# Forming the low halves of three graph layers on VectorE, straight from PSUM

## The chip, the cores and the metric

The kernel runs on one core of one Trainium2 chip. The metric is device time of one execution in microseconds (us); lower is better. The same program is run three times and the median is given.

## The reference

The input is `x` of 64 graphs x 128 nodes x 256 features, with an adjacency matrix of 128 x 128 per graph. Four blocks follow each other, each as `x = x + block(layernorm(x))`:

```
1  attention:  w_i = q_i . (adj @ k)_i / 16,  x += softmax(w over the 128 nodes) * v
2  dense experts: gate = softmax(x Wg + b), threshold, renormalise;  x += sum_e gate_e (x W_e + b_e), 8 experts of 256x256
3  graph layers: s = adj @ (h W_l) + b_l, three times, relu after the first two;  x += s
4  routed experts: 2048 tokens (16 graphs), top 2 of 8 experts, x += sum_k w_k gelu(x w1_e) w2_e
```

All of it is float32. The change is in block 3.

## The kernel before, in words

Block 1 runs first over all 64 graphs. Blocks 2 and 3 run together in 64 software-pipelined **steps**, one for each graph g; block 4's 23 tiles of 256 routed tokens run between step 21 and step 22, and its results are added to the first 16 graphs' outputs in steps 26 to 57. Each engine has its own hand-written instruction order; semaphores connect them.

Products are made to float32 accuracy from two halves: a value is rounded to a high half (fp32r), the rest is the low half, and `split_product` (L89 to L91) issues three matmuls: low x high, high x low, high x high. Someone therefore has to make a high and a low half of each left operand.

Block 3 is computed as `(adj @ h) W`: `aggregate(l, g)` (PE, L1489) puts `h^T adj^T` of layer l into PSUM (bank 7 for l = 0 and 1, bank 6 for l = 2), the two halves `aT_hi[l]` and `aT_lo[l]` are formed from it, and `support(l, g)` (PE, first matmul L1506 for l = 0 and 1) multiplies them with the layer's weights. `relu` on ScalarE (L836) makes the next layer's input, `finish` on VectorE (L1219) adds the third layer's result.

In step g, layer 0 belongs to graph g-1, and layers 1 and 2 to graph g-2. TensorE's order in a step is: `turn_gw(g)` (L1468, the first matmul of each step); experts 0 and 1 of g; **support(1, g-2)**; one expert product; `turn_a(g+1)`; aggregate(0, g-1); aggregate(2, g-2); `bias(g)`; two expert products; `gate(g+1)`; support(0, g-1); an expert product; support(2, g-2); the first expert product of g+1; aggregate(1, g-1).

VectorE's order in a step is: `combine(g, 0)` with `norm_a` inside; `norm_b(g-1)`; `finish(g-3)`; `combine(g, 1)`; `low_a(g+1)`; `low_agg(g-1)`, the low half of layer 0; `combine(g, 2)`; statistics and the gate of later graphs; in every second step of 26 to 57 two passes of block 4's sum (the "summed" steps); `combine(g, 3)`; `merge`; `stats_b`. `combine(g, c)` weighs and adds two experts' results (L1193); `combine(g, 0)` is the one whose row reads `even<-bank,gw,x`. Most steps stand in loops whose body is two steps.

How the halves are made before: for all three layers ScalarE copies the bank to `aT_hi[l]` (L825). Layer 0: VectorE subtracts that from the bank (`low_agg`, L1134). Layers 1 and 2: ScalarE copies the bank a second time, as plain float32, to `aT[l]` (L830), and GpSimd, which works from SBUF, subtracts (`split_agg`, L600). On ScalarE the copies of layer 2 stand behind `keep_bias(g)`, which waits for TensorE's `bias(g)`.

Of the kernel before, what the change touches and what calls it, by code (L numbers as in the profile page):

```python
# [23 lines left out]
ALU = mybir.AluOpType  # L24
ACT = mybir.ActivationFunctionType
AX = mybir.AxisListType
F32 = mybir.dt.float32
# [3 lines left out]
P = 128  # L31
# [6 lines left out]
AGG_BANK = (7, 7, 6)  # L38
# [55 lines left out]
def build(nc, x, adj, nodemask, Wqk, Wv, W_gate, b_gate, W_thr, b_thr, W_exp, b_exp,  # L94
# [22 lines left out]
    with ctx:  # L117
# [75 lines left out]
        aT_lo = [sb(f"aT_lo{i}", [P, D], F32R) for i in range(3)]  # L193
        aT = [None] + [sb(f"aT{i}", [P, D]) for i in (1, 2)]
        hid = [sb(f"hid{i}", [P, D]) for i in range(2)]
# [346 lines left out]
        def _(pool):  # L542
# [52 lines left out]

            def split_agg(l, g):

                pool.wait_ge(sem(f"aT{l}_kept"), g.n + 1)
                wait_from(pool, sem(f"sup{l}_done"), g.n)
                nc.gpsimd.tensor_tensor(aT_lo[l][:, :], aT[l][:, :], aT_hi[l][:, :].bitcast(F32),  # L600
                                        ALU.subtract).then_inc(sem(f"aT{l}_split"), 1)

            def attend(g):
# [14 lines left out]

            def step(g, nx2=True, b1=True, b2=True, routed=None, rows=None, summed=None):
                if routed is not None:  # L620
                    slots_out(routed)
                if summed is not None:
                    slots_in(summed)
                if b1:
                    add_b3(g.plus(-1))
                if nx2:
                    attend(g.plus(2))
                if routed is not None:
                    scatter(routed, 0)
                if summed is not None:  # L630
                    gather(summed, 0)
                if b2:
                    split_agg(2, g.plus(-2))
                if nx2:
                    norm_rstd(pool, LNA, "c", g.n + 2)
                if rows is not None:
                    rstd_rows(rows)
                if routed is not None:
                    scatter(routed, 1)
                if summed is not None:  # L640
                    gather(summed, 1)
                if b1:
                    split_agg(1, g.plus(-1))
                norm_rstd(pool, LNB, "d", g.n)
# [50 lines left out]
            norm_rstd(pool, LNA, "c", 1)  # L695
            step(Graph(0, 0, 0), b1=False, b2=False)
            step(Graph(1, 0, 1), b2=False)
            step(Graph(2, 1, 0))
# [25 lines left out]
            add_b3(LAST)  # L724
            split_agg(2, PENULT)
            split_agg(1, LAST)
            split_agg(2, LAST)


        @block.scalar  # L730
        def _(act):
# [89 lines left out]

            def hi_agg(l, g, keep=True):
                act.wait_ge(sem(f"agg{l}_done"), g.n + 1)
                wait_from(act, sem(f"sup{l}_done"), g.n)
                high = nc.scalar.copy(aT_hi[l][:, :], bank[AGG_BANK[l]][:, 0:D])  # L825
                if not keep:
                    high.then_inc(sem("aT0_hi"), 1)
                else:
                    wait_from(act, sem(f"aT{l}_split"), g.n)
                    nc.scalar.copy(aT[l][:, :], bank[AGG_BANK[l]][:, 0:D]).then_inc(sem(f"aT{l}_kept"), 1)  # L830

# [16 lines left out]
            def step(g, nxt=True, nx2=True, b1=True, b2=True, rows=None):  # L848
                one, two = g.plus(-1), g.plus(-2)
                keep_gwT(g)  # L850
                if nx2:
                    scale_v(g.plus(2))
                if b2:
                    relu(1, two)
                if nxt:
                    hi_a(g.plus(1))
                if b1:
                    hi_agg(0, one, keep=False)
                keep_bias(g)
                if b2:  # L860
                    hi_agg(2, two)
                if nxt:
                    gate_exp(g.plus(1))
                if b1:
                    relu(0, one)
                if rows is not None:
                    high_rows(rows)
                if b1:
                    hi_agg(1, one)
# [75 lines left out]
            relu(1, PENULT)  # L945
            hi_agg(0, LAST, keep=False)
            hi_agg(2, PENULT)
# [7 lines left out]
        def _(dve):  # L955
# [174 lines left out]

            def low_agg(g):
                dve.wait_ge(sem("aT0_hi"), g.n + 1)
                wait_from(dve, sem("sup0_done"), g.n)
                nc.vector.tensor_tensor(aT_lo[0][:, :], bank[7][:, 0:D], aT_hi[0][:, :].bitcast(F32),  # L1134
                                        ALU.subtract).then_inc(sem("aT0_split"), 1)

# [84 lines left out]

            def step(g, nxt=True, nx2=True, b1=True, b3=True, routed=False, summed=None):
                one, new = g.plus(-1), g.plus(1)
                combine(g, 0, between=(lambda: norm_a(new)) if nxt else None)
                if b1:
                    norm_b(one)
                if b3:
                    finish(g.plus(-3), routed)
                combine(g, 1, between=lambda: low_gw(g))
                if nxt:  # L1230
                    low_a(new)
                if b1:
                    low_agg(one)
                combine(g, 2)
                if nx2:
                    stats_a(g.plus(2), between=lambda: gate_start(new))
                elif nxt:
                    gate_start(new)
                if nxt:
                    gate_end(new)  # L1240
                if summed is not None:
                    add_first(summed)
                combine(g, 3)
                if summed is not None:
                    add_second(summed)
                merge(g)
                stats_b(g)
# [70 lines left out]
            dve.wait_ge(sem("route_w_in"), 16)  # L1318
            step(Graph(0, 0, 0), b1=False, b3=False)
            step(Graph(1, 0, 1), b3=False)  # L1320
            step(Graph(2, 1, 0), b3=False)
# [29 lines left out]
            step(Graph(B - 2, B // 2 - 1, 0), nx2=False)  # L1351
            step(Graph(B - 1, B // 2 - 1, 1), nxt=False, nx2=False)
            norm_b(LAST)
            finish(Graph(B - 3, B // 2 - 2, 1))
            low_agg(LAST)
            finish(PENULT)
            finish(LAST)


        @block.tensor  # L1360
        def _(pe):
# [113 lines left out]
            def aggregate(l, g):  # L1475

                if l == 0:
                    pe.wait_ge(sem("d_normed"), g.n + 1)
                    pe.wait_ge(sem(f"adjT_in{g.par}"), (g.half + 1) * 16)
                    wait_from(pe, sem("aT1_kept"), g.n)  # L1480
                elif l == 1:
# [11 lines left out]
            def support(l, g):  # L1493
# [5 lines left out]
                elif l == 1:  # L1499
                    pe.wait_ge(sem("hid0_ready"), g.n + 1)  # L1500
                    wait_from(pe, sem("hid1_ready"), g.n)
                else:
                    pe.wait_ge(sem("aT2_kept"), g.n + 1)
                to = bank[SUPPORT_BANK[l]][:, 0:D]
# [154 lines left out]
```

## Time and profile before

| | |
|---|---|
| three runs | 1174.58, 1176.76, 1177.43 us; median 1176.76 us |
| the profiled execution | 1174.55 us, of which 1172.4 us lie between its first and last instruction |
| busy in that span | PE 95%, VectorE (DVE) 76%, GpSimd (POOL) 54%, ScalarE (ACT) 49% |
| steps 0 to 21, tiles, steps 22 to 63 | from about 203 us, from about 430 us, from about 713 us |
| mean granted TensorE clock | 0.981 |

The span is the profiled part; the 2.15 us around it are launch and end. A busy share is an average over stages; what a change is worth is read from the stage it lies in.

### The profile page before, as it was taken

Reading aid. Unit: us, or ns where it says so; the run is one execution under the profiler, and the core shown is the slowest. Engines: PE = TensorE matmul, PEld = TensorE weight load, DVE = VectorE, ACT = ScalarE, POOL = GpSimd, SP = SyncE. Lnnn points to the kernel's source line nnn. Section 1 sums busy time; section 2 is a strip of 40 time slices with the busy share of each in tenths; the row PEclk is TensorE's granted clock in tenths of the full one; section 3 lists DMA queues with packets and bytes.
Section 4 is the critical chain, followed back from the end, with each engine's and each line's share of the span. In section 5 each row is a group of like instructions: output and inputs, shape, how many; then the busy total and the mean of one; then the engine's idle time right before and its main releaser. Section 6 shows DMA issues by size and latency. Waiting matters only on the chain.

```text
span 1172.4 us, 28327 instructions
## 1 busy us (share of the span) xinstructions
PE 1109.5 (95%) x7123; PEld 978.7 (83%) x7123; DVE 895.4 (76%) x2584; ACT 572.5 (49%) x1571; POOL 634.0 (54%) x960
## 2 busy tenths in 40 slices
PE   3889995999999989999999999999999999999996
PEld 2666774788888879999999998888888888888885
DVE  6687774888888876777777774888888888888883
ACT  2666563333434456777767774333333343333432
POOL 3353331366666655776767763455555655555442
PEclk8999997999999998999999999999999999999998
DMA  6566655122212315666566652122122221222100
GB/s 167 173 193 214 222 170 173 30 75 70 74 64 68 106 50 178 219 216 220 195 221 222 207 188 79 53 70 70 63 69 69 74 69 63 70 69 74 56 20 21
DMA packets 129951, 137.83 MB, mean 118 GB/s; under 512 B 15772, under 2 KB 121720, under 8 KB 129912
## 3 DMA queue, kind: packets, MB, share of 16 engines
q1 hardware_dynamic: 126840, 128.99, 34.5%
q0 software_dynamic: 3072, 8.39, 2.0%
q8 instruction: 15, 0.25, 0.1%
q14 instruction: 24, 0.20, 0.1%
HBM read 98.02 MB, written 39.32 MB: 117 GB/s over the span
## 4 chain that ended last, share of the span: by engine, by line
PE 81%; DVE 7%; issue 6%; POOL 2%; ACT 2%; DMA 1%; DVEq 0%; POOLq 0%; SPq 0%; ACTq 0%
PE bank L89 21%; PE bank L90 21%; PE bank L91 21%; PE bank L1489 7%; PE bank L1405 2%; PE bank L1506 2%; DVE msplit L1298 1%; PE bank L1391 1%; DVE msplit L1291 1%; PE bank L1445 1%; PE bank L1434 1%; POOL rstd L336 1%; DVE xn L343 1%; PE bank L1472 1%; DVE stats L323 1%
## 5 line engine op out<-in xcount | busy, mean ns | idle before, releaser
L89 PE MATMUL bank<-wsplit,xT_lo 128*128 128x512 f32 x512 | 209.2, 409 | 1.2 <-ACT my L909 1.2
L90 PE MATMUL bank<-wsplit,xT_hi 128*128 128x512 f32 x512 | 203.4, 397 | 0.0
L91 PE MATMUL bank<-wsplit,xT_hi 128*128 128x512 f32 x512 | 202.3, 395 | 0.0
L681 POOL TENSOR_TENSOR h_lo<-hf,h_hi 128x512 fp32r<-128x512 f32 x92 | 159.3, 1759 | 34.5 <-ACT hf L904 34.1
L600 POOL TENSOR_TENSOR aT_lo<-aT,aT_hi 128x256 fp32r<-128x256 f32 x128 | 98.6, 771 | 144.5 <-ACT aT L830 143.4
L1193 DVE SCALAR_TENSOR_TENSOR even<-bank,gw,even 128x256 f32<-128x256 f32 x320 | 153.2, 479 | 27.8 <-PE bank L91 23.8
L825 ACT CAST aT_hi<-bank 128x256 fp32r<-128x256 f32 x192 | 71.8, 374 | 134.7 <-PE bank L1489 134.1
L333 POOL TENSOR_SCALAR veps<-mv 128x1 f32<-128x1 f32 x128 | 28.3, 221 | 170.1 <-DVE mv L327 163.1
L91 PEld LDWEIGHTS bank<-wsplit,xT_hi 128*128 128x128 f32 x512 | 96.6, 189 | 23.6
L89 PE MATMUL bank<-mT_hi,msplit 128*128 128x256 f32 x368 | 106.3, 289 | 6.7 <-issue 4.6
L89 PE MATMUL bank<-gnn_hi,aT_lo 128*128 128x256 f32 x384 | 109.0, 284 | 1.5 <-POOL aT_lo L600 1.5
L91 PE MATMUL bank<-gnn_hi,aT_hi 128*128 128x256 f32 x384 | 108.4, 282 | 0.0
L90 PE MATMUL bank<-gnn_lo,aT_hi 128*128 128x256 f32 x384 | 108.2, 282 | 0.0
L836 ACT ACTIVATE hid<-bank 128x256 f32<-128x256 f32 x128 | 47.9, 374 | 122.0 <-PE bank L91 122.0
L89 PEld LDWEIGHTS bank<-wsplit,xT_lo 128*128 128x128 f32 x512 | 97.6, 191 | 11.0 <-issue 1.4
L89 PE MATMUL bank<-msplit,h_lo 128*128 128x256 f32 x368 | 106.3, 289 | 0.4
L91 PE MATMUL bank<-mT_hi,msplit 128*128 128x256 f32 x368 | 105.0, 285 | 0.0
L90 PE MATMUL bank<-mT_lo,msplit 128*128 128x256 f32 x368 | 105.0, 285 | 0.0
L90 PE MATMUL bank<-msplit,h_hi 128*128 128x256 f32 x368 | 104.1, 283 | 0.0
L91 PE MATMUL bank<-msplit,h_hi 128*128 128x256 f32 x368 | 104.0, 283 | 0.0
L90 PEld LDWEIGHTS bank<-wsplit,xT_hi 128*128 128x128 f32 x512 | 97.1, 190 | 8.1
L614 POOL TENSOR_TENSOR x2b<-x,b_all 128x256 f32<-128x256 f32 x64 | 46.6, 729 | 76.3 <-DVE xo L1219 76.3
(193 smaller groups left out, 3230.3 us busy)
## 6 DMA issues: line engine op xcount, KB each, us to landing
wraw<-in_L_ffn_w_dram SPq DMA_DIRECT2D x46, 1024.0 KB, 5.3
kept<-st SPq DMA_DIRECT2D x64, 192.0 KB, 1.9
xa<-in_x_dram SPq DMA_DIRECT2D x64, 128.0 KB, 2.1
vin<-kept SPq DMA_DIRECT2D x64, 128.0 KB, 2.0
xin<-in_x_dram SPq DMA_DIRECT2D x64, 128.0 KB, 2.2
out_dram<-xo SPq DMA_DIRECT2D x64, 128.0 KB
routed_x<-zeros SPq DMA_DIRECT2D x23, 256.0 KB, 2.2
mx<-routed_x SPq DMA_DIRECT2D x23, 256.0 KB, 2.7
```

The costliest lines, as they stand in the source:

```text
L89: pe.matmul(out, lhs_lo, rhs_hi, start=first, stop=False)
L90: pe.matmul(out, lhs_hi, rhs_lo, start=False, stop=False)
L91: return pe.matmul(out, lhs_hi, rhs_hi, start=False, stop=last)
L333: nc.gpsimd.tensor_scalar(veps[:, :], mean_var[:, 1:2], EPS, None, ALU.add).then_inc(sem(name + "_veps"), 1)
L600: nc.gpsimd.tensor_tensor(aT_lo[l][:, :], aT[l][:, :], aT_hi[l][:, :].bitcast(F32), ALU.subtract).then_inc(sem(f"aT{l}_split"), 1)
L614: nc.gpsimd.tensor_tensor(x2b[g.par][:, :], x2[g.par][:, :], b3_all[:, :], ALU.add).then_inc(sem("x2b_ready"), 1)
L681: nc.gpsimd.tensor_tensor(h_lo[g.par][:, q * 512:(q + 1) * 512], hf[q][:, :], h_hi[g.par][:, q * 512:(q + 1) * 512].bitcast(F32), ALU.subt ...
L825: high = nc.scalar.copy(aT_hi[l][:, :], bank[AGG_BANK[l]][:, 0:D])
L836: nc.scalar.activation(hid[l][:, :], bank[SUPPORT_BANK[l]][:, 0:D], ACT.Relu).then_inc(sem(f"hid{l}_ready"), 1)
L1193: nc.vector.scalar_tensor_tensor(out=dst[:, :], in0=bank[EXPERT_BANK[c]][:, h * D:(h + 1) * D], scalar=gw[g.par][:, e:e + 1], in1=start[:, ...
L1405: nc.tensor.matmul(bank[6 + g.par][:, 0:D], adjTm[g.par][:, :], xn[g.par][:, :], start=True, stop=True).then_inc(sem("agg_done"), 1)
L1489: last = nc.tensor.matmul(bank[AGG_BANK[l]][:, c * P:(c + 1) * P], src[:, c * P:(c + 1) * P], adjTs[g.par][:, :], start=True, stop=True)
```

## The change

Layers 1 and 2 are treated as layer 0 was. ScalarE's second copies (128 of them), the tiles `aT[1]` and `aT[2]`, and GpSimd's 128 `split_agg` passes are gone. VectorE's `low_agg` takes the layer as an argument and reads that layer's bank. In a step it now runs three times: layer 1 of graph g-2 at the very start, layers 0 and 2 one behind the other ahead of `combine(g, 2)`. TensorE's waits for `aT1_kept` and `aT2_kept` become waits for VectorE's pass, or go.

```diff
@@ GpSimd
-            def split_agg(l, g):
-                pool.wait_ge(sem(f"aT{l}_kept"), g.n + 1)
-                wait_from(pool, sem(f"sup{l}_done"), g.n)
-                nc.gpsimd.tensor_tensor(aT_lo[l][:, :], aT[l][:, :], aT_hi[l][:, :].bitcast(F32),
-                                        ALU.subtract).then_inc(sem(f"aT{l}_split"), 1)
...
-                if b2:
-                    split_agg(2, g.plus(-2))
                 if nx2:
                     norm_rstd(pool, LNA, "c", g.n + 2)
...
-                if b1:
-                    split_agg(1, g.plus(-1))
                 norm_rstd(pool, LNB, "d", g.n)
...
             add_b3(LAST)
-            split_agg(2, PENULT)
-            split_agg(1, LAST)
-            split_agg(2, LAST)
@@ ScalarE
-            def hi_agg(l, g, keep=True):
+            def hi_agg(l, g):
                 act.wait_ge(sem(f"agg{l}_done"), g.n + 1)
                 wait_from(act, sem(f"sup{l}_done"), g.n)
-                high = nc.scalar.copy(aT_hi[l][:, :], bank[AGG_BANK[l]][:, 0:D])
-                if not keep:
-                    high.then_inc(sem("aT0_hi"), 1)
-                else:
-                    wait_from(act, sem(f"aT{l}_split"), g.n)
-                    nc.scalar.copy(aT[l][:, :], bank[AGG_BANK[l]][:, 0:D]).then_inc(sem(f"aT{l}_kept"), 1)
+                nc.scalar.copy(aT_hi[l][:, :], bank[AGG_BANK[l]][:, 0:D]).then_inc(sem(f"aT{l}_hi"), 1)
@@ VectorE
-            def low_agg(g):
+            def low_agg(l, g):
-                dve.wait_ge(sem("aT0_hi"), g.n + 1)
+                dve.wait_ge(sem(f"aT{l}_hi"), g.n + 1)
...
             def step(...):
+                if b2:
+                    low_agg(1, g.plus(-2))
                 combine(g, 0, between=(lambda: norm_a(new)) if nxt else None)
...
                 if b1:
-                    low_agg(one)
+                    low_agg(0, one)
+                if b2:
+                    low_agg(2, g.plus(-2))
                 combine(g, 2)
...
+            low_agg(1, PENULT)
             norm_b(LAST)
             finish(Graph(B - 3, B // 2 - 2, 1))
-            low_agg(LAST)
+            low_agg(0, LAST)
+            low_agg(2, PENULT)
+            low_agg(1, LAST)
             finish(PENULT)
+            low_agg(2, LAST)
             finish(LAST)
@@ TensorE
                 if l == 0:
...
-                    wait_from(pe, sem("aT1_kept"), g.n)
+                    wait_from(pe, sem("aT1_split"), g.n)
...
-                else:
-                    pe.wait_ge(sem("aT2_kept"), g.n + 1)
```

## Rows read from the trace of the kernel before

**Rows 1.** Page, part 1: busy time, share of span, instructions.

```profile
PE 1109.5 (95%) x7123; PEld 978.7 (83%) x7123; DVE 895.4 (76%) x2584; ACT 572.5 (49%) x1571; POOL 634.0 (54%) x960
```

**Rows 2.** Windows: stretch, its length, then busy time and count of each engine.

```profile
242.60:385.40 142.80, 142.80 (x899) 126.93 (x898) 117.59 (x393) 56.36 (x196) 95.27 (x154) 1.00 0.21 71
```

**Rows 3.** Timeline of two summed-stage steps: start, duration, instruction, [idle before, releaser].

```profile
927.25 0.27 PE L1468 MATMUL bank<-ident,gw 128*128 128x128 f32 x1
...
930.96 0.40 DVE L343 TENSOR_SCALAR xn<-x,mvb,rstdb 128x256 f32<-128x256 f32 x1
...
931.60 0.68 PE L1489 MATMUL bank<-adjTs,xn 128*128 128x128 f32 x4 [0.23 <-DVE xn L343]
...
937.91 0.27 PE L1468 MATMUL bank<-ident,gw 128*128 128x128 f32 x1
...
948.11 0.27 PE L1468 MATMUL bank<-ident,gw 128*128 128x128 f32 x1
```

**Rows 4.** Tile views: duration in ns as min/median/max, first and last start.

```profile
L830 ACT COPY aT<-bank x128: 377/382/394, 222.7 to 1165.7; 128x256 f32<-128x256 f32 x128
L600 POOL TENSOR_TENSOR aT_lo<-aT,aT_hi x128: 717/737/1779, 223.1 to 1166.1; 128x256 fp32r<-128x256 f32 x128
L1134 DVE TENSOR_TENSOR aT_lo<-bank,aT_hi x64: 412/424/425, 218.2 to 1158.6; 128x256 fp32r<-128x256 f32 x64
```

**Rows 5.** Timeline, VectorE: combine 2 and the next combine 0.

```profile
299.56 0.48 DVE L1193 SCALAR_TENSOR_TENSOR even<-bank,gw,even 128x256 f32<-128x256 f32 x1 [0.52 <-PE bank L91]
...
305.41 0.48 DVE L1193 SCALAR_TENSOR_TENSOR even<-bank,gw,x 128x256 f32<-128x256 f32 x1 [0.52 <-issue]
...
933.67 0.48 DVE L1193 SCALAR_TENSOR_TENSOR even<-bank,gw,even 128x256 f32<-128x256 f32 x1
...
939.10 0.48 DVE L1193 SCALAR_TENSOR_TENSOR even<-bank,gw,x 128x256 f32<-128x256 f32 x1
...
943.88 0.48 DVE L1193 SCALAR_TENSOR_TENSOR even<-bank,gw,even 128x256 f32<-128x256 f32 x1 [0.53 <-PE bank L91]
...
950.70 0.48 DVE L1193 SCALAR_TENSOR_TENSOR even<-bank,gw,x 128x256 f32<-128x256 f32 x1 [0.52 <-PE bank L91]
```

**Rows 6.** Timeline, TensorE: support of layer 1 begins.

```profile
940.12 0.28 PE L1506 MATMUL bank<-brow,ones_rows 128*128 128x256 f32 x1
940.24 0.28 PE L89 MATMUL bank<-gnn_hi,aT_lo 128*128 128x256 f32 x1
```

**Rows 7.** Timeline, ScalarE: layer 2's high half in the same step.

```profile
943.44 0.38 ACT L825 CAST aT_hi<-bank 128x256 fp32r<-128x256 f32 x1
```

**Rows 8.** Timeline, end of kernel: a pass of VectorE releases TensorE.

```profile
1158.56 0.42 DVE L1134 TENSOR_TENSOR aT_lo<-bank,aT_hi 128x256 fp32r<-128x256 f32 x1 [0.88 <-ACT aT_hi L825]
...
1159.04 0.39 PE L1506 MATMUL bank<-brow,ones_rows 128*128 128x256 f32 x1 [0.47 <-DVE aT_lo L1134]
1159.26 0.29 PE L89 MATMUL bank<-gnn_hi,aT_lo 128*128 128x256 f32 x1
```

**Rows 9.** Timeline, TensorE, step 19 and the first tile.

```profile
396.44 0.27 PE L1468 MATMUL bank<-ident,gw 128*128 128x128 f32 x1
...
407.30 0.27 PE L1468 MATMUL bank<-ident,gw 128*128 128x128 f32 x1
...
430.10 0.36 PE L89 MATMUL bank<-mT_hi,msplit 128*128 128x256 f32 x1 [2.10 <-DVE mT_lo L1285]
```

**Rows 10.** Timeline, end of kernel: ScalarE's high half, TensorE behind GpSimd.

```profile
1161.57 0.37 ACT L825 CAST aT_hi<-bank 128x256 fp32r<-128x256 f32 x1 [1.00 <-PE bank L1489]
...
1163.07 0.39 PE L1506 MATMUL bank<-brow,ones_rows 128*128 128x256 f32 x1 [1.54 <-POOL aT_lo L600]
```

**Rows 11.** Timeline, VectorE: two subtracting passes behind each other.

```profile
953.69 0.41 DVE L1128 TENSOR_TENSOR xT_lo<-bank,xT_hi 128x256 fp32r<-128x256 f32 x1
954.02 0.42 DVE L1134 TENSOR_TENSOR aT_lo<-bank,aT_hi 128x256 fp32r<-128x256 f32 x1
```

**Rows 12.** View of line L1202, VectorE's merge of two SBUF tiles.

```profile
L1202 DVE TENSOR_TENSOR x<-even,odd x64: 414/425/427, 213.5 to 1154.3; 128x256 f32<-128x256 f32 x64
```

More of the change, by code:

```diff
@@ L615, in add_b3, with step @@
                     sem("x2b_ready"), 1)
-            def step(g, nx2=True, b1=True, b2=True, routed=None, rows=None, summed=None):
+            def step(g, nx2=True, b1=True, routed=None, rows=None, summed=None):
                 if routed is not None:
@@ L695, in _ @@
             norm_rstd(pool, LNA, "c", 1)
-            step(Graph(0, 0, 0), b1=False, b2=False)
-            step(Graph(1, 0, 1), b2=False)
+            step(Graph(0, 0, 0), b1=False)
+            step(Graph(1, 0, 1))
             step(Graph(2, 1, 0))
@@ L857, in step @@
                 if b1:
-                    hi_agg(0, one, keep=False)
+                    hi_agg(0, one)
                 keep_bias(g)
@@ L945, in _ @@
             relu(1, PENULT)
-            hi_agg(0, LAST, keep=False)
+            hi_agg(0, LAST)
             hi_agg(2, PENULT)
@@ L1129, in low_a @@
                                         ALU.subtract).then_inc(sem("c_split"), 1)
-            def low_agg(g):
-                dve.wait_ge(sem("aT0_hi"), g.n + 1)
-                wait_from(dve, sem("sup0_done"), g.n)
-                nc.vector.tensor_tensor(aT_lo[0][:, :], bank[7][:, 0:D], aT_hi[0][:, :].bitcast(F32),
-                                        ALU.subtract).then_inc(sem("aT0_split"), 1)
+            def low_agg(l, g):
+                dve.wait_ge(sem(f"aT{l}_hi"), g.n + 1)
+                wait_from(dve, sem(f"sup{l}_done"), g.n)
+                nc.vector.tensor_tensor(aT_lo[l][:, :], bank[AGG_BANK[l]][:, 0:D], aT_hi[l][:, :].bitcast(F32),
+                                        ALU.subtract).then_inc(sem(f"aT{l}_split"), 1)
             def low_gw(g):
@@ L1220, in finish, with step @@
                     sem("x3_ready"), 1)
-            def step(g, nxt=True, nx2=True, b1=True, b3=True, routed=False, summed=None):
+            def step(g, nxt=True, nx2=True, b1=True, b2=True, b3=True, routed=False, summed=None):
                 one, new = g.plus(-1), g.plus(1)
+                if b2:
+                    low_agg(1, g.plus(-2))
                 combine(g, 0, between=(lambda: norm_a(new)) if nxt else None)
@@ L1318, in _ @@
             dve.wait_ge(sem("route_w_in"), 16)
-            step(Graph(0, 0, 0), b1=False, b3=False)
-            step(Graph(1, 0, 1), b3=False)
+            step(Graph(0, 0, 0), b1=False, b2=False, b3=False)
+            step(Graph(1, 0, 1), b2=False, b3=False)
             step(Graph(2, 1, 0), b3=False)
```

1 line of the change is left out of this document (removed).

## The prediction, made before the changed kernel was run

> **What bounds the kernel now.** I first read the busy shares: TensorE 95%, VectorE 76%, GpSimd 54%, ScalarE 49% [rows 1]. The change takes work from the two idlest engines and gives it to the second busiest, so the first question is how much room VectorE has in the steps, not in the average. Next come the windows: in steps 4 to 17 TensorE is busy for all of 142.80 us [rows 2]; these are 14 steps of 10.20 us. There TensorE is the bound and nothing makes it wait. In the stage of the summed steps (26 to 57) the timeline shows steps of 10.66 and 10.20 us in turn (927.25, 937.91, 948.11), and in the longer one aggregate(0) is released by VectorE's `norm_b` [rows 3]. So VectorE is late there already, by 0.46 us in each pair of steps.
>
> Then I read VectorE's own chain. From `combine(g, 2)` to the next `combine(g+1, 0)` it runs 5.43 us in a plain step (933.67 to 939.10), 5.85 us where the loop turns (299.56 to 305.41), and 6.82 us in a summed step at whose end the loop turns (943.88 to 950.70) [rows 5]. The last two rows of each kind show 0.52 us idle at the start of the step; the releaser is given once as "issue" and once as a TensorE line, but it stands in every second step at the same place, so I take it for the loop's turn and not for a wait that new work could fill. The idle time that VectorE does have is the 0.52 to 0.53 us ahead of `combine(g, 2)`, where it waits for TensorE [rows 5].
>
> **The change, part by part.** All prices are in us.
>
> Removed from ScalarE: 128 copies of 0.38; from GpSimd: 128 passes of 0.74, one of them 1.78 [rows 4]. In the steady steps both engines have idle time and TensorE does not wait for them, so I cost this at nothing there; it pays only in the tail, below. ScalarE's copy for layer 2 comes behind its high half, so that half is not earlier by its removal.
>
> Added to VectorE: 128 passes of the form it already runs 64 times, PSUM and SBUF in, 0.42 each [rows 4]; 0.84 a step against 0.53 of idle time. Where they stand matters more than the sum, because they close a loop. Take L1506, the start of support(1, g-2), as the step's mark on TensorE. From it:
>
> 1. to the end of layer 2's high half on ScalarE: 940.12 to 943.82, 3.70 [rows 6, 7]. It stands behind aggregate(2), `bias` and `keep_bias`, so VectorE can't have it sooner;
> 2. hand-off to VectorE: 0.06, taken from VectorE's hand-off to TensorE at 1158.98 to 1159.04 [rows 8];
> 3. the new pass for layer 2: 0.42 [rows 4]. Behind it wait `combine(g, 2)`, the gate and all that follows;
> 4. from `combine(g, 2)` to the end of the step: 5.43, 5.85 or 6.82 [rows 5];
> 5. the new pass for layer 1, first in the next step: 0.42. Behind it on VectorE waits `combine(g+1, 0)` and, through it, `norm_b`;
> 6. hand-off 0.06 to the next L1506, and 0.10 more because a matmul after a real wait is followed after 0.22 (1159.04 to 1159.26) where 0.12 is usual (940.12 to 940.24) [rows 6, 8].
>
> Plain step: 3.70 + 0.06 + 0.42 + 5.43 + 0.42 + 0.16 = 10.19, against TensorE's own 10.20: no loss, and no room left. Step with the loop's turn: 10.61, a loss of 0.41. Summed step with the loop's turn: 11.58, that is 1.38 over 10.20; 0.46 of it is lost today [rows 3], so 0.92 more. VectorE's passes alone would make less than this, so the loop through TensorE and ScalarE decides.
>
> Counts. Loop turns outside the summed stage: five in steps 6 to 17, one each in 22 to 25 and 58 to 61: 7 x 0.41 = 2.9. Summed steps: 15 at a loop's turn and one ahead of the loop, 16 x 0.92 = 14.7. Steps 18 to 21 have further VectorE work between them (block 4's first weights and rows); step 19 takes 10.86 already (396.44 to 407.30), and the first tile waits for VectorE's `mT_lo` [rows 9]. There each pass counts in full: three steps x 0.84 = 2.5. I bound it by 1.7 (one pass hides in each) and 3.4 (four steps).
>
> Tail. Behind the last step the layers run one after another. From the start of the high half to TensorE it now takes 1.50 (1161.57 to 1163.07); TensorE stands idle 1.54 there, and so in three places [rows 10]. With one engine less in the relay it is 0.37 + 0.06 + 0.42 + 0.06 = 0.91, so 0.6 less in two of them, and about half of that in the first, where VectorE is still busy: -1.5, between -1.2 and -1.8.
>
> Sum: 2.9 + 14.7 + 2.5 - 1.5 = 18.6. The profiled execution took 1174.55 with 2.15 around its span, so 1193.2 in its terms. It lies 2.2 below the median of the runs, 1176.76; the same sum on the median is 1195.4. I say 1194.
>
> Bounds of the hand-off and the pass. At the least a pass delays the next instruction by less than its 0.42, since VectorE overlaps ends and starts: two such passes start 0.33 apart (953.69, 954.02) [rows 11]. Then the loop is 0.09 shorter: 7 x 0.32 + 16 x 0.83 + 1.7 - 1.8 = 15.4, so 1190. At the most a hand-off costs what `norm_b` shows, 931.36 to 931.60 or 0.24 [rows 3], in place of 0.06: 10.37 for a plain step, so some 38 plain steps lose 0.17 each (6.5), with 7 x 0.59 + 16 x 1.10 + 3.4 - 1.2 = 23.9: 30.4 in all, so 1205. I take 0.06 because rows 8 show this very pass releasing this very matmul.
>
> A rule speaks against this change. The Trainium skill, in "Perfetto Trace Analysis", section "Optimizing Scalar/DVE Operations", says that where VectorE is saturated, moving work from it to ScalarE or GpSimd may help; here work goes the other way. By that rule the sign would be the same as mine; the size in this text comes from the rows alone.
>
> **Rivals.**
>
> *A: the layer 2 pass hides.* If the high half of layer 2 were on hand when VectorE comes to its idle 0.53, only the pass for layer 1 would count. Plain steps and loop turns then fit (the latter 3.76 + 5.85 + 0.58 = 10.19), a summed step takes 3.76 + 6.82 + 0.58 = 11.16, 0.50 over today; 16 x 0.50 + 2.5 - 1.5 = 9.0: 1184. For it speaks the idle time; against it that the high half ends at 943.82 [rows 7] and the idle time at 943.88 [rows 5].
>
> *B: the loop is longer than I make it.* VectorE then sets the pace of plain steps too, and TensorE waits in all of them: 1205. For it speaks that a plain step has 0.01 of room; against it rows 8.
>
> *C: all of it hides.* If the 0.52 at the loop's turn is a wait for TensorE, as one of the two rows has it, the layer 1 pass falls into it, and the layer 2 pass into the other. Then only steps 18 to 21 and the tail change, +2.5 and -1.5: 1175 to 1178, the same within what can be measured. Against it: the other row, of the same length at the same place, names no engine, only "issue" [rows 5].
>
> *D: faster, through the SBUF port.* If GpSimd's passes held VectorE up, their removal would speed VectorE. It decides once VectorE gains over 1.68 (four new passes) less its idle times, plus 0.46, in a pair of steps; the 15 waits of 0.46 (one in each turn of the summed loop) would go, and 1.5 in the tail: -8.4, 1166. Against it: VectorE's `merge`, with two inputs in SBUF, takes 414 to 427 ns in all 64 cases [rows 12], whereas GpSimd's pass varies from 717 to 1779 ns [rows 4]; if one waits for the other, it is GpSimd that waits. "SBUF - State Buffer", section "Who interferes with whom", of the Trainium skill says that the two engines share a port and the one that issues second is blocked; the trace shows no VectorE pass so blocked.
>
> **How the numbers follow.** Forecast 0.68 (own range 1190 to 1200), A 0.10, B 0.10, C 0.05, D 0.07. The range goes from A's time, less 1, to B's, plus 1: 1183 to 1206. It leaves out C, D and the far ends of A and B, under 2 in 10. A measurement of this kernel can tell a difference of about 0.3% (3.5 us) from none. Slower: forecast, A and B, 0.88; same: C, 0.05; faster: D, 0.07.
>
> **What the changed profile would show.** Right: L1506 of layer 1 idle before, released by VectorE's `aT_lo`, by about 1 us in every second summed step and by under 0.5 us at other loop turns; TensorE's turn-to-turn time still 10.20 in plain steps, 10.6 at loop turns, 11.5 to 11.6 in summed ones; VectorE waiting for ScalarE's `aT_hi` ahead of the layer 2 pass, in place of its wait for TensorE ahead of `combine(g, 2)`; the waits of 1.54 in the tail down to 0.9. Wrong: plain steps at 10.3 or more (B), no idle time of VectorE ahead of the layer 2 pass (A), VectorE's old passes shorter than before (D), or support(1) not waiting after a loop's turn (C).

## The result and the profile after

| | before | changed |
|---|---|---|
| time, median (lowest to highest) | 1176.24 us (1174.58 to 1177.43, 4 runs) | 1188.75 us (1188.18 to 1189.68, 4 runs) |
| profiled execution, span | 1174.55, 1172.4 us | 1188.18, 1186.1 us |

The changed kernel is slower by 1.1%: ratio 1.011, 95% interval 1.0095 to 1.0125, or 12.5 us on the medians. The forecast was 1194 with a range of 1183 to 1206; the measured 1188.75 lies in that range, but below the 1190 to 1200 that the prediction gave its own mechanism.

The busy shares alone say little. From part 1 of the page of the changed kernel, the answer to [rows 1]:

```profile
PE 1116.0 (94%) x7123; PEld 974.7 (82%) x7123; DVE 926.9 (78%) x2712; ACT 542.4 (46%) x1443; POOL 535.9 (45%) x832
```

VectorE has 128 instructions more and 31.5 us more busy time, ScalarE 30 and GpSimd 98 us less; VectorE still is idle for a fifth of the span. What the change costs is in the time from one step to the next. The table takes the start of TensorE's `turn_gw` as the mark of each step (L1468 before, L1456 after; timeline of TensorE in the two profiled executions, us):

| steps | before | changed | difference |
|---|---|---|---|
| plain steps | 10.20 | 10.20 | 0 |
| turns of the loops outside the summed stage (7) | 10.20 | 10.45 to 10.49 | 7 x 0.26 = 1.8 |
| first step of the summed loop | 10.22 | 10.84 | 0.6 |
| summed steps at a loop's turn (14) | 10.66 to 10.68 | 11.42 to 11.44 | 14 x 0.765 = 10.7 |
| the step behind that loop's last turn | 10.52 | 11.27 | 0.75 |
| steps 18, 19, 20 | 11.05, 10.86, 10.60 | 11.33, 10.93, 11.11 | 0.28 + 0.07 + 0.51 = 0.9 |
| from the last `turn_gw` to the end | 26.90 | 23.27 | -3.6 |

These add up to 11.2. The stretch from step 21 through block 4 also grew by 1.1 (295.87 to 296.99), but in the kernels run below, also in those that leave it as it was before, it took 295.65 to 298.13, so this is no effect that one execution can show; nor is the 1.5 us by which the first stage was longer in this execution (the span differs by 13.7).

One turn of the summed stage in the timeline of the changed kernel, which answers to [rows 3, 5 to 7]:

```profile
927.24 0.27 PE L1456 MATMUL bank<-ident,gw 128*128 128x128 f32 x1
...
929.45 0.28 PE L1492 MATMUL bank<-brow,ones_rows 128*128 128x256 f32 x1
...
932.76 0.38 ACT L810 CAST aT_hi<-bank 128x256 fp32r<-128x256 f32 x1
...
933.18 0.42 DVE L1114 TENSOR_TENSOR aT_lo<-bank,aT_hi 128x256 fp32r<-128x256 f32 x1 [0.47 <-ACT aT_hi L810]
...
933.52 0.47 DVE L1173 SCALAR_TENSOR_TENSOR even<-bank,gw,even 128x256 f32<-128x256 f32 x1
...
937.44 0.27 PE L1456 MATMUL bank<-ident,gw 128*128 128x128 f32 x1
...
940.23 0.42 DVE L1114 TENSOR_TENSOR aT_lo<-bank,aT_hi 128x256 fp32r<-128x256 f32 x1 [0.41 <-issue]
...
940.78 0.38 PE L1492 MATMUL bank<-brow,ones_rows 128*128 128x256 f32 x1 [0.75 <-DVE aT_lo L1114]
...
948.87 0.27 PE L1456 MATMUL bank<-ident,gw 128*128 128x128 f32 x1
```

Here the loop can be read off. TensorE starts support(1) at 929.45. ScalarE's high half of layer 2 ends at 932.76 + 0.38 = 933.14; VectorE has waited 0.47 for it and starts the layer 2 pass at 933.18. `combine(g, 2)` follows 0.34 later, and 6.71 us after that comes layer 1's pass, first in the next step. It ends at 940.65, and TensorE, idle for 0.75, starts the next support(1) at 940.78. From support(1) to support(1) it is 11.33 us, and 0.10 more with the slow first matmul: 11.43, the time from 937.44 to 948.87. TensorE's own work would need 10.20. Over the whole span VectorE's wait for ScalarE ahead of these passes adds up to 29.8 us (page of the changed kernel, part 5: line, operation, count; busy, mean ns; idle before and its main releaser):

```profile
L1114 DVE TENSOR_TENSOR aT_lo<-bank,aT_hi 128x256 fp32r<-128x256 f32 x192 | 80.8, 421 | 39.3 <-ACT aT_hi L810 29.8
```

The end of the kernel, TensorE and the last `finish` in the timeline of the changed kernel, answering to [rows 8, 10]:

```profile
1173.24 0.39 PE L1492 MATMUL bank<-brow,ones_rows 128*128 128x256 f32 x1 [1.40 <-DVE aT_lo L1114]
...
1179.33 0.38 PE L1492 MATMUL bank<-brow,ones_rows 128*128 128x256 f32 x1 [0.92 <-DVE aT_lo L1114]
...
1182.53 0.38 PE L89 MATMUL bank<-gnn_hi,aT_lo 128*128 128x256 f32 x1 [0.92 <-DVE aT_lo L1114]
...
1183.54 0.42 DVE L1199 TENSOR_TENSOR xo<-bank,x2b 128x256 f32<-128x256 f32 x1 [1.06 <-PE bank L91]
```

Of the three waits of 1.54 us that stood here before, the first is 1.40 and the other two are 0.92. That is 1.4 of the 3.6 us. Another 0.7 lies between the last wait and `finish`: 1.01 us (1182.53 to 1183.54) where before it was 1.69 (1166.90 to 1168.59). The windows from the third support to `finish`, after and then before, have the same 17 matmuls and weight loads (length, busy time and count of TensorE, its weight loads, VectorE, ScalarE, GpSimd; granted clock; DMA):

```profile
1179.30:1183.50 4.20, 2.77 (x17) 2.17 (x17) 0.73 (x2) 0.76 (x2) 0.00 (x0) 1.00 0.09 31
```

```profile
1163.00:1168.60 5.60, 3.47 (x17) 2.78 (x17) 0.01 (x1) 1.03 (x3) 0.74 (x2) 0.78 0.00 0
```

Before, the clock was granted at 0.78 in the mean of this stretch, that is in part of it at its lower level, 1.2 GHz; after, it stayed at 2.4. That is a difference between these two executions, and the change is not shown to be its cause: the same 17 matmuls of `tail_only` (below), with waits as short as those of the changed kernel, ran at 0.85 (windows of `tail_only`):

```profile
1166.30:1171.20 4.90, 3.37 (x17) 2.68 (x17) 0.80 (x4) 0.76 (x2) 0.00 (x0) 0.85 0.08 27
```

The remaining 1.25 us is time between the last `finish` and the end of the span (3.81 before, 2.56 after), and a last 0.3 lies between the waits. The 1.25 us has a source as well. At the end of its program each engine has an instruction named DRAIN. GpSimd's takes 6.08 us in all these kernels and begins with GpSimd's last pass (view of line L117, GpSimd, before and then after):

```profile
L117 POOLq DRAIN  x1: 6082/6082/6082, 1166.1 to 1166.1; - x1
```

```profile
L117 POOLq DRAIN  x1: 6076/6076/6076, 1174.9 to 1174.9; - x1
```

Before, GpSimd's last pass is the split for the very last support, so its DRAIN runs to 1172.2, 0.2 us ahead of the end of the span (1172.4), and is what the kernel ends on. In the changed kernel it is over at 1181.0, before `finish` starts.

### The profile page after: what moved, and what is told of

Its sections match the earlier page's. It is cut to its first block, busy times and chain, and to the rows that moved or that the text cites. A ratio compares the mean times of both kernels' runs of the same rounds, so it can differ in the third digit from the quotient of the medians.

```text
span 1186.1 us, 28110 instructions
## 1 busy us (share of the span) xinstructions
PE 1116.0 (94%) x7123; PEld 974.7 (82%) x7123; DVE 926.9 (78%) x2712; ACT 542.4 (46%) x1443; POOL 535.9 (45%) x832
## 4 chain that ended last, share of the span: by engine, by line
PE 68%; DVE 14%; issue 9%; ACT 3%; POOL 2%; DMA 2%; DVEq 1%; SPq 1%; ACTq 0%; POOLq 0%
PE bank L89 18%; PE bank L90 17%; PE bank L91 17%; PE bank L1477 7%; PE bank L1492 2%; DVE msplit L1282 2%; PE bank L1393 2%; DVE msplit L1275 1%; PE bank L1379 1%; PE bank L1422 1%; DVE even L1173 1%; DVE stats L322 1%; DVE odd L1173 1%; DVE aT_lo L1114 1%; DMA xa<-in_x_dram 1%
## 5 line engine op out<-in xcount | busy, mean ns | idle before, releaser
L1114 DVE TENSOR_TENSOR aT_lo<-bank,aT_hi 128x256 fp32r<-128x256 f32 x192 | 80.8, 421 | 39.3 <-ACT aT_hi L810 29.8
```

What stands on the lines that cost most here:

```text
L1114: nc.vector.tensor_tensor(aT_lo[l][:, :], bank[AGG_BANK[l]][:, 0:D], aT_hi[l][:, :].bitcast(F32), ALU.subtract).then_inc(sem(f"aT{l}_split ...
```

## The experiments

The question is whether the loop of the prediction (TensorE to ScalarE to VectorE and back, closed by both passes) sets the price, or VectorE's amount of work (each of the 128 passes costing the same), or the place of one of the two passes. The step times quoted are taken as above, from the timeline of each kernel's profiled execution. Each kernel was timed beside the kernel before, whose median lay between 1174.93 and 1177.19; the ratios leave these differences out.

**One layer put back, and one pass moved.** `l1_back` and `l2_back` are the changed kernel with one layer's half formed the old way:

```diff
 # l1_back, ScalarE and GpSimd (l2_back: the same for layer 2)
+                    nc.scalar.copy(aT[l][:, :], bank[AGG_BANK[l]][:, 0:D]).then_inc(sem(f"aT{l}_kept"), 1)
...
+                if b1:
+                    split_agg(1, g.plus(-1))
                 norm_rstd(pool, LNB, "d", g.n)
 # VectorE
-                if b2:
-                    low_agg(1, g.plus(-2))
                 combine(g, 0, ...)
```

`l1_early` keeps VectorE's work and changes its order:

```diff
-                if b2:
-                    low_agg(1, g.plus(-2))
                 combine(g, 0, ...)
...
                 merge(g)
+                if b1:
+                    low_agg(1, one)
                 stats_b(g)
...
-            low_agg(1, PENULT)
```

Expected of `l1_back`:

> Layer 1's half as before the change (ScalarE's second copy, GpSimd's pass), layers 2 and 0 on VectorE. Loop theory (TensorE, ScalarE's high half, VectorE to the next step, closed by both passes): without the pass for layer 1, support(1) is free and only norm_b binds in a summed step, 11.43 less the 0.31 by which norm_b trails, less 0.34: 10.78 us; other loop turns back to 10.20; the tail loses about 1.2 of its gain. 16 x 0.65 + 1.8 + 1.0 - 1.2 = 12: about 1177. Load theory (each of the 128 new passes costs the same wherever it stands): half of the 12.5 comes back, about 1182.5, the same as with layer 2 put back. Position theory (only the pass ahead of the step's first combine costs): 1174 to 1176.

Expected of `l2_back`:

> Layer 2's half as before the change, layers 1 and 0 on VectorE. Loop theory: combine(g, 2) starts again when TensorE lets it, the pass for layer 1 still stands ahead of the next combine and norm_b; summed step 10.66 + 0.34 = 11.0, other loop turns 10.20: 16 x 0.43 + 1.8 + 1.0 - 1.2 = 8.5 less than 1188.8, about 1180.5, between the kernel before and the changed one and slower than with layer 1 put back. Load theory: about 1182.5. Position theory: no gain, about 1188.

Expected of `l1_early`:

> The changed kernel with layer 1's pass moved from the start of the next step to the end of the step, between merge and stats_b; VectorE executes the same instructions. Loop theory: support(1) no longer waits for what lies between, the loop's turn among it; what is left is norm_b, 0.31 behind: 15 x 0.3 + 7 x 0.26 = 6.3 less than 1188.8, about 1182.5. Load theory: no change, 1188.8. Position theory (the pass costs because it delays the next combine): the pass still delays it, no change, 1188.8.

Measured against the kernel before on the same chip (1176.59): `l1_back` 1183.25, ratio 1.0056 (1.0043 to 1.0070); `l2_back` 1182.62, 1.0055 (1.0041 to 1.0068); `l1_early` 1184.84, 1.0075 (1.0062 to 1.0088). By these times the load theory looks right for the first two: each gives back about half. The step times say something else. In both kernels every loop turn outside the summed stage is back at 10.20 to 10.22, where half of the load would leave 10.33, and plain steps never moved at all.

`l2_back` was expected at 1180.5 and came 2.1 us above it: its summed turn is 11.13 where 11.0 was expected; support(1) still waits for layer 1's pass (TensorE and VectorE, timeline of `l2_back`):

```profile
910.37 0.27 PE L1469 MATMUL bank<-ident,gw 128*128 128x128 f32 x1
...
912.85 0.42 DVE L1131 TENSOR_TENSOR aT_lo<-bank,aT_hi 128x256 fp32r<-128x256 f32 x1 [0.41 <-issue]
...
913.41 0.38 PE L1507 MATMUL bank<-brow,ones_rows 128*128 128x256 f32 x1 [0.66 <-DVE aT_lo L1131]
...
921.50 0.27 PE L1469 MATMUL bank<-ident,gw 128*128 128x128 f32 x1
```

`l1_early` was expected at 1182.5 and came 2.3 us above it. Its summed turn is 11.18 (11.13 expected), and the turns of steps 8 to 16 are 10.26 to 10.29 (10.20 expected); what TensorE waits for is now `norm_b`, by 0.46 (timeline of `l1_early`):

```profile
912.56 0.27 PE L1455 MATMUL bank<-ident,gw 128*128 128x128 f32 x1
...
917.43 0.68 PE L1476 MATMUL bank<-adjTs,xn 128*128 128x128 f32 x4 [0.46 <-DVE xn L342]
...
923.74 0.27 PE L1455 MATMUL bank<-ident,gw 128*128 128x128 f32 x1
```

VectorE does the same work in another order, and each summed turn is faster by 0.25 us: the amount of work alone does not set it. And the pass for layer 1 in front of the combine is not all of it either, since `l2_back`, which keeps it there, gains as much as `l1_back`.

`l1_back` missed: 1177 was expected. Its summed turns are of two lengths, 10.96 to 10.98 in seven cases and 11.51 to 11.54 in the other seven. The timeline of `l1_back` shows a long turn (912.88 to 924.39), a plain step and a short turn (together 924.39 to 945.57, of which the short turn is 10.98), and what GpSimd and VectorE do in the long and in the short turn:

```profile
912.88 0.27 PE L1468 MATMUL bank<-ident,gw 128*128 128x128 f32 x1
...
913.80 0.93 POOL L600 TENSOR_TENSOR aT_lo<-aT,aT_hi 128x256 fp32r<-128x256 f32 x1 [1.87 <-ACT aT L826]
...
914.05 0.96 DVE L1198 TENSOR_TENSOR x<-even,odd 128x256 f32<-128x256 f32 x1
...
924.39 0.27 PE L1468 MATMUL bank<-ident,gw 128*128 128x128 f32 x1
...
935.51 1.26 POOL L600 TENSOR_TENSOR aT_lo<-aT,aT_hi 128x256 fp32r<-128x256 f32 x1 [1.87 <-ACT aT L826]
...
935.76 0.42 DVE L1198 TENSOR_TENSOR x<-even,odd 128x256 f32<-128x256 f32 x1
...
945.57 0.27 PE L1468 MATMUL bank<-ident,gw 128*128 128x128 f32 x1
```

GpSimd's pass for layer 1 and VectorE's `merge`, both with two inputs in SBUF, now start at about the same time. At 913.80 GpSimd's pass took 0.93, 0.2 above the median of these passes (0.73), and the `merge` beside it 0.96 in place of 0.42; at 935.51 it was GpSimd's that took 1.26 and the `merge` 0.42. The seven long merges (0.96 or 0.97 each) are the seven long turns: 7 x 0.55 = 3.9 us of the 6.2 by which 1177 was missed. The rest is the 0.19 by which the other turns exceed 10.78, 14 times: 2.7. Together they are 6.6.

The Trainium skill, "SBUF — State Buffer", section "Who interferes with whom", has this rule: the engine that issues first holds the shared port for its whole instruction, and a VectorE instruction with two SBUF inputs contends with a GpSimd one that reads SBUF. The rows agree that the two contend. They don't show the rest: by the starts recorded GpSimd was first both times, and yet each lost once; and the `merge` that lost was held up by 0.54, where GpSimd's pass beside it had 0.68 still to run.

**One pass more.** `double2` is the changed kernel with layer 2's subtraction done twice:

```diff
                 if b2:
...
+                    nc.vector.tensor_tensor(spare[g.par][:, :], bank[AGG_BANK[2]][:, 0:D],
+                                            aT_hi[2][:, :].bitcast(F32), ALU.subtract).then_inc(sem("spared"), 1)
                     low_agg(2, g.plus(-2))
```

> The changed kernel with one more VectorE pass a step: layer 2's subtraction is done twice, the first time into a spare tile. Loop theory (the loop is 10.03 us in a plain step, TensorE needs 10.20): plain steps 10.37, 0.17 more in some 32 of them; loop turns 10.80 and summed turns 11.77, 0.34 more each; steps 18 to 21 1.0 more: 5.4 + 2.4 + 5.4 + 1.0 = 14, about 1203. Load theory (each pass costs what each of the 128 cost on the mean, 0.1 us): 1195, the same in every step. Load theory in its strong form (VectorE is full, a pass costs its whole pitch): 62 x 0.33 = 20, 1209.

Measured: 1203.26 against 1177.19, ratio 1.0223 (1.0209 to 1.0237). In the summed stage plain steps took 10.35 to 10.40 and the turns 11.77 to 11.79; the loop turns of steps 8 to 16 took 10.78 to 10.79. This is the loop theory's forecast for these three kinds of step (10.37, 11.77 and 10.80), and neither of the load's two; the turns of steps 24 and 60 took 10.71 and 11.04. A plain step and a summed one in the timeline of `double2`:

```profile
892.74 0.27 PE L1461 MATMUL bank<-ident,gw 128*128 128x128 f32 x1
...
903.09 0.27 PE L1461 MATMUL bank<-ident,gw 128*128 128x128 f32 x1
...
906.78 0.38 PE L1497 MATMUL bank<-brow,ones_rows 128*128 128x256 f32 x1 [0.79 <-DVE aT_lo L1115]
...
910.68 0.42 DVE L1220 TENSOR_TENSOR spare<-bank,aT_hi 128x256 fp32r<-128x256 f32 x1 [0.39 <-ACT aT_hi L811]
911.03 0.41 DVE L1115 TENSOR_TENSOR aT_lo<-bank,aT_hi 128x256 fp32r<-128x256 f32 x1
...
914.86 0.27 PE L1461 MATMUL bank<-ident,gw 128*128 128x128 f32 x1
```

The second pass starts 0.35 after the first, and a turn becomes 0.35 longer: that is the price of a pass in the loop, less than its 0.41. A plain step has 0.17 of room and lost 0.18.

**The other half of the long turn.** If the loop is right, the summed turn is long also because two further passes of VectorE, block 4's sums (`add_first`, `add_second`), lie in it. They were given to GpSimd, in four kernels of which this is the core:

```diff
 # VectorE
-                if summed is not None:
-                    add_first(summed)
                 combine(g, 3)
-                if summed is not None:
-                    add_second(summed)
 # GpSimd, in the odd step, behind norm_rstd(pool, LNA, "c", g.n + 2)
...
+                nc.gpsimd.tensor_scalar(facc[:, :], fy[0][:, :], rwf[:, 0:1], None, ALU.mult).then_inc(sem("f0"), 1)
+                nc.gpsimd.tensor_scalar(fz[:, :], fy[1][:, :], rwf[:, 1:2], None, ALU.mult).then_inc(sem("f0"), 1)
...
+                nc.gpsimd.tensor_tensor(facc[:, :], facc[:, :], fx[:, :], ALU.add).then_inc(sem("f1"), 1)
...
+                nc.gpsimd.tensor_tensor(fo[:, :], facc[:, :], fz[:, :], ALU.add).then_inc(sem("f2"), 1)
```

`after_sumpool` and `early_sumpool` are the changed kernel and `l1_early` with this, `before_sumpool` the kernel before, and `best` the kernel before with this and the tail of `tail_only` (below).

Expected of `after_sumpool`:

> The changed kernel with block 4's final sums (two VectorE passes in each of 16 summed steps) done by GpSimd in the following step, as two scalings and two additions; VectorE keeps all three layers' passes. Loop theory: combine(g, 2) to the next combine is again what it is at any loop's turn, so a summed step takes 10.46 in place of 11.43: 16 x 0.97 = 15 less, about 1173.5, and TensorE waits 0.2 to 0.3 us for aT_lo at every loop turn. Rival (the pair of passes isn't it; GpSimd or the transfers of the sums hold the summed steps): 1186 to 1189.

Expected of `before_sumpool`:

> The kernel before with the same sums moved from VectorE to GpSimd. Loop theory: the 0.46 us that TensorE waits for norm_b in each summed step goes, 15 x 0.46 = 7 less, about 1169. Rival (GpSimd, which here also splits two layers, becomes late, since its passes take 0.74 to 1.78 us, and delays support(1) or support(2)): 1176 or more.

Expected of `early_sumpool`:

> The changed kernel with both: layer 1's pass ahead of stats_b and the sums on GpSimd. Loop theory: nothing is left that closes the loop late, all steps 10.20 but those beside block 4's first weights: the kernel before less 7 in the summed steps and 3.6 in the tail, plus 2 in steps 18 to 21: about 1168. Rival (VectorE's load): the same as with the sums moved alone, 1173.5.

Expected of `best`:

> The kernel before with the sums on GpSimd and VectorE's passes only behind the last step. Relay and loop theory: 7 + 1.5 to 3.6 less than 1176.2: 1165.5 to 1168, the fastest of all. Rival: the two don't add up and it is no faster than with the sums moved alone.

All four missed. Against 1174.93 for the kernel before, in the order of the expectations: 1186.62 (ratio 1.0105, 1.0090 to 1.0121), 1195.49 (1.0179, 1.0165 to 1.0193), 1185.33 (1.0086, 1.0073 to 1.0100) and 1192.73 (1.0152, 1.0138 to 1.0166). The summed turns took 11.3, 11.9, 11.3 and 11.9. The rivals named for `after_sumpool` and `before_sumpool` had it: GpSimd became the late one. The timeline of `after_sumpool` shows its four passes, 934.93 to 938.88, ahead of `rstdb`, and VectorE's `norm_b` waiting for that:

```profile
934.93 0.95 POOL L666 TENSOR_SCALAR facc<-fy,rwf 128x256 f32<-128x256 f32 x1 [0.21 <-POOL rwf L664]
...
938.14 0.74 POOL L671 TENSOR_TENSOR fo<-facc,fz 128x256 f32<-128x256 f32 x1 [0.26 <-POOL facc L669]
...
939.18 0.57 POOL L337 TENSOR_TENSOR rstdb<-vepsb,minus_half 128x1 f32<-128x1 f32 x1
...
939.86 0.41 DVE L344 TENSOR_SCALAR xn<-x,mvb,rstdb 128x256 f32<-128x256 f32 x1 [0.45 <-POOL rstdb L337]
```

In `before_sumpool` layer 1's split waits behind them as well, and support(1) for that (timeline):

```profile
939.52 0.72 POOL L602 TENSOR_TENSOR aT_lo<-aT,aT_hi 128x256 fp32r<-128x256 f32 x1
...
940.38 0.39 PE L1504 MATMUL bank<-brow,ones_rows 128*128 128x256 f32 x1 [1.46 <-POOL aT_lo L602]
```

So these four say nothing on the loop; they put the work at a place where GpSimd had none to spare. In `after_sum2` the scalings stand ahead of `norm_rstd(pool, LNA, "c", ...)` and the additions behind it:

```diff
                     attend(g.plus(2))
+                if adds is not None:
+                    scale_up(adds)
...
                     norm_rstd(pool, LNA, "c", g.n + 2)
+                if adds is not None:
+                    add_up(adds)
```

> The changed kernel with block 4's sums on GpSimd again, but the two scalings right behind the attention add and the two additions behind the norm that follows, where GpSimd stands idle for 3.24 us twice, so that rstd_b isn't behind them. Loop theory: combine(g, 2) to the next combine is that of any loop turn; summed turn 10.46 in place of 11.43: 15 x 0.97 + 0.4 = 15 less than 1188.8, about 1173.5. Rival (VectorE's two sums aren't what makes the summed turn long): 11.3 again, 1186 to 1189.

Measured: 1180.01 against 1177.19, ratio 1.0024 (1.0014 to 1.0033), 8.7 us less than the changed kernel's 1188.75, but 6.5 above the 1173.5 expected. Summed turns took 10.88: much of the way to 10.46, and 0.42 short of it. Nearly all of these 0.42 have a place. GpSimd's first addition starts 0.12 ahead of the small pass that writes `gw`, and that takes 0.64 where 0.23 or 0.24 is usual (timeline of `after_sum2`, GpSimd and VectorE):

```profile
934.54 0.74 POOL L673 TENSOR_TENSOR facc<-facc,fx 128x256 f32<-128x256 f32 x1
...
934.66 0.64 DVE L1175 TENSOR_SCALAR gw<-gsel,gri 128x24 f32<-128x24 f32 x1
```

`after_sum3` moves the two additions to behind the scalings:

```diff
                     scale_up(adds)
+                    add_up(adds)
...
-                if adds is not None:
-                    add_up(adds)
```

> The run before this one left 10.88 in the summed turns where 10.46 was expected; there VectorE's small pass that writes gw took 0.64 in place of 0.23, with GpSimd's first addition beside it. Here the two additions stand right behind the scalings, ahead of GpSimd's next norm, so that none of them runs beside that pass or the merge. Contention theory (a GpSimd pass that has begun holds up a VectorE pass with both sides in SBUF): gw takes 0.23 again, summed turns 10.46, 15 x 0.42 = 6.3 less than 1180.0, about 1173.7, unless another pass of the gate is now held up, which the trace would show by its length. Rival (the 0.42 is VectorE's own, from the order of its work): 10.88 and 1180 again.

Measured: 1178.85 against 1177.13, ratio 1.0014 (1.0004 to 1.0023); summed turns 10.83 to 10.88. The time is not the 1173.7 of the theory, but the exception that was named with it came about. `gw` takes 0.23 again, and now `gad`, an earlier pass of the gate, takes 0.54 in place of 0.17, behind GpSimd's second addition (timeline of `after_sum3`):

```profile
932.66 0.73 POOL L674 TENSOR_TENSOR fo<-facc,fz 128x256 f32<-128x256 f32 x1 [0.26 <-POOL facc L672]
...
932.88 0.54 DVE L1163 SCALAR_TENSOR_TENSOR gad<-ge,gthr 128x8 f32<-128x8 f32 x1
...
933.86 0.23 DVE L1174 TENSOR_SCALAR gw<-gsel,gri 128x24 f32<-128x24 f32 x1
```

The delay, 0.37 to 0.41 in most steps, follows GpSimd's pass from one VectorE instruction to another, in all 16 steps of either kernel. By subtraction the turns would be about 10.47 without it, as the loop theory has them; no kernel here shows them without it.

**The tail alone, and the two together.** `tail_only` is the kernel before, with VectorE forming the low halves of the three supports behind the last step:

```diff
-            split_agg(2, PENULT)
-            split_agg(1, LAST)
-            split_agg(2, LAST)
...
+            low_tail(2, PENULT, 1)
+            low_tail(1, LAST, 1)
             finish(PENULT)
+            low_tail(2, LAST, 2)
             finish(LAST)
```

> The kernel before with VectorE forming the low halves only behind the last step (three passes). Relay theory: the three waits of 1.54 us fall to about 0.9; 1.2 to 1.8 us less than before, and up to 3.6 if the clock, which stood at 0.78 in this stretch before and at 1.00 in the changed kernel, comes back too: 1172.6 to 1175. Rival (the relay isn't the cause, the tail's gain of 3.6 in the changed kernel came with the work moved in the steps): 1176.2.

Measured: 1173.12 against 1176.59, ratio 0.9972 (0.9960 to 0.9983). The steps are those of the kernel before, and the stretch from the last `turn_gw` to the end is 24.1 in place of 26.90. The first wait stays, since it is for a half that GpSimd splits in the last step itself; the other two fall to 0.92, and GpSimd's DRAIN, which starts at 1161.9 here, is over before `finish` (timeline of `tail_only`, TensorE):

```profile
1160.16 0.39 PE L1514 MATMUL bank<-brow,ones_rows 128*128 128x256 f32 x1 [1.54 <-POOL aT_lo L600]
...
1166.37 0.39 PE L1514 MATMUL bank<-brow,ones_rows 128*128 128x256 f32 x1 [0.92 <-DVE aT_lo L1139]
...
1169.57 0.50 PE L89 MATMUL bank<-gnn_hi,aT_lo 128*128 128x256 f32 x1 [0.92 <-DVE aT_lo L1139]
```

`best2` joins this with the sums of `after_sum2` in the kernel before:

> The kernel before with the sums on GpSimd in those two places and VectorE's passes only behind the last step. Loop theory: the 0.46 us of each summed turn goes (7) and the tail's 2.8: about 1166. Rival (GpSimd has its two splits as well here, and a pass of it ahead of VectorE's merge holds that up by 0.54, as in the run with layer 1 put back): 15 x 0.1 to 0.5 more, 1168 to 1174.

Measured: 1167.83 against 1177.19, ratio 0.9917 (0.9904 to 0.9931), the fastest kernel here, 9.4 us under the kernel before. All steps of the summed stage are now TensorE's 10.20, two of them 20.40 (timeline of `best2`):

```profile
897.63 0.27 PE L1478 MATMUL bank<-ident,gw 128*128 128x128 f32 x1
...
918.03 0.27 PE L1478 MATMUL bank<-ident,gw 128*128 128x128 f32 x1
```

`gw` is held up here too, in 15 steps, and no step is longer for it; that VectorE has the time because the two new passes are not in its loop is what the loop theory says, and was not tested by itself.

## Why the prediction came out as it did

The sign, and the place of the cost, were right; four sizes were not, and the tail's gain had two parts that the prediction did not name.

*The loop* was the mechanism. The row for layer 1's support shows the wait of 0.75 that was foretold for every second summed step ("about 1 us"), released by VectorE's `aT_lo`; VectorE waits for ScalarE's `aT_hi` ahead of the layer 2 pass, by 0.47; plain steps stay at 10.20. `double2` showed that the loop and not VectorE's load sets it, by lengthening each kind of step by what the loop's arithmetic gives.

*The steps that were mis-sized* are 3 and 4. Step 3 priced the layer 2 pass at 0.42. It pushes what stands behind it by 0.34 (933.18 to 933.52), though it is 0.42 long; [rows 11] had this pitch, and the text took it for the bound and the duration for the sum. Layer 1's pass, step 5, does count with its whole 0.42 (940.23 to 940.65), since TensorE waits for its end. Step 4, the rest of VectorE's step, was 6.71 and not 6.82, because VectorE stands idle for 0.41 at the loop's turn in place of 0.52. The two hand-offs were 0.04 and 0.13, together 0.05 more than the two at 0.06. The summed turn so became 11.43 and not 11.58; other loop turns lose 0.26 and not 0.41; and a plain step has 0.17 of room and not 0.01. In the sums: 12.1 in place of 14.7 for the 16 summed steps, and 1.8 in place of 2.9 for the seven turns.

*Steps 18 to 21* were put at 2.5, each pass "in full". Steps 18 to 20 lost 0.9. What the first tile loses on top can't be told from the spread of that stretch.

*The tail* was put at -1.5 and gave -3.6. The shorter relay is worth nearly what was foretold: 0.14 + 0.62 + 0.62 = 1.4. What was left out is GpSimd's DRAIN: 1.25 us go because GpSimd's last pass no longer stands at the very end. Another 0.7 is the clock's lower level in the last supports of the execution before; no run shows that this part comes with the change, as `tail_only` has the short waits and the lower level too. `tail_only` shows that the gain belongs to the tail and not to the steps: it has 2.8 of the 3.6, with little of the clock's part (1.60 from the last wait to `finish`, against 1.69 before).

With these sizes the terms give 1.8 + 12.1 + 0.9 - 3.6 = 11.2, against 12.5 measured on the medians (the other 1.3 has no place that the traces show); the forecast's 18.6 was too large because every term of it erred to the same side.

*The rivals.* A is out: VectorE came to the layer 2 pass ahead of the high half, and waited. B is out by the plain steps; their limit is 0.17 away, as the extra pass showed. C is out by the wait of 0.75. D is out too: no kind of VectorE pass became shorter by more than 0.013 in the mean, and its `merge` takes 0.41 to 0.43 after as before. But two sentences against D were wrong already for the trace of before: that if one of the two engines waits for the other, it is GpSimd, and that no VectorE pass is shown blocked. They were read from the `merge` alone. In that trace 60 VectorE passes took over 0.12 us more than the median of their kind, each with a GpSimd pass running beside it, together some 51 us more. One of them (timeline of before, GpSimd and VectorE; then the view of the tile, duration in ns as min/median/max):

```profile
215.83 0.71 POOL L614 TENSOR_TENSOR x2b<-x,b_all 128x256 f32<-128x256 f32 x1
215.89 0.81 DVE L343 TENSOR_SCALAR xn<-x,mvb,rstdb 128x256 f32<-128x256 f32 x1
```

```profile
L343 DVE TENSOR_SCALAR xn<-x,mvb,rstdb x64: 397/412/809, 215.9 to 1156.9; 128x256 f32<-128x256 f32 x64
```

D fails all the same, for another reason: nearly all of the 60 stand beside GpSimd passes that the change leaves in place, and only one, at 418.83, beside one of the 128 that it takes away.

The rule of the Trainium skill ("Perfetto Trace Analysis", "Optimizing Scalar/DVE Operations") pointed to the same sign, and moving VectorE's sums to GpSimd gained where GpSimd had the time for them; but VectorE was not saturated, at 76% before. What decided was whether a pass stood in the loop.

*Open* remain: why the clock fell in the last supports of some kernels and not of others (it stayed at 1.00 in `best2` and was 0.78 in `best`, with the same tail), how much the first tile loses, and why `l1_back`'s shorter turns are 10.97 and not 10.78.

## What to carry to other kernels

An engine that is busy three quarters of the time can still have no room: add up the loop that runs from one mark on the bounding engine through the others back to it, and compare it with that engine's own time for a step; a pass added to a loop that sets the step lengthened it here by the pass's pitch (0.35 in `double2`), and in plain steps, where the loop had room, two more passes cost nothing. Price an added pass by the distance between the starts of two such passes in the trace, and by its duration only where another engine waits for its end. And before work is handed to an idler engine, look at what will stand behind it there, and which passes of its neighbour it will run beside.

## What the runs showed of the hardware

A VectorE pass beside a running GpSimd pass can be held up, and a small one loses nearly as much as a large one: `merge` (128x256, two inputs in SBUF) 0.96 in place of 0.42, `xn` (128x256, one tile input) 0.81 in place of 0.41, `gw` (128x24) 0.64 in place of 0.24, `gad` (128x8) 0.54 in place of 0.17. In `l1_back` GpSimd's pass and the `merge`, started about 0.25 us apart, met in 15 steps, and VectorE lost in seven of them. The trace of the kernel before shows it too, though not on the `merge`.

GpSimd's DRAIN at the end of the program takes 6.08 us in every kernel here. Where GpSimd's last pass stood some 2.5 us ahead of the last `finish` (the kernel before, `before_sumpool`, `l2_back`), the span ended 3.8 us behind the start of `finish`; in the other eleven, where GpSimd was done earlier, 2.6.

TensorE's granted clock in the last supports does not go by the waits alone: it was 0.78 in the mean in the kernel before, whose waits were 1.54, and 1.00 in the changed kernel, with waits of 0.92, but 0.85 in `tail_only` with those same waits of 0.92, and 1.00 in `l1_back` with a wait of 1.54 ahead of the third support. The matmuls of the last support started 0.21 apart before (1167.71 to 1167.92) and 0.12 in the changed kernel (1182.76 to 1182.87).
